# Cross-attention kernel: the score products of every head pair from the second batch on as 64-row, 128-token matmuls, two at a time in the row halves of the array

## Chip, cores and metric

One Trainium2 chip; the program runs on one of its cores. The metric is the device time of one execution in microseconds (us), of which the median of several runs is taken. Engines are named as in the profile: PE is the matmul side of TensorE, PEld its weight loads (LDWEIGHTS), DVE is VectorE, ACT is ScalarE, POOL is GpSimd, SP is SyncE.

## What is computed

32 batches of 512 tokens attend to 77 context keys each, with 16 heads of 64 dimensions, everything in float32:

```python
xs = layernorm(state, ln_gamma, ln_beta)
xc = layernorm(context, ln_gamma, ln_beta)
q = split_heads(xs @ Wq + bq)        # 512 -> 1024
k = split_heads(xc @ Wk + bk)
v = split_heads(xc @ Wv + bv)
scores = jnp.einsum('bhqd,bhkd->bhqk', q, k) * scale
attn = jax.nn.softmax(scores, axis=-1)
o = jnp.einsum('bhqk,bhkd->bhqd', attn, v)
out = o @ Wo + bo
return out + state
```

## The kernel before

**Stages.** A first block (to about 240 us) splits the weights into a high and a low part, projects all the context to keys and values and parks them in DRAM. The rest is the attention block (`attend`), a loop over the 32 batches: batch 0 and 1 are written out (`past` 0 and 1), batches 2 to 31 run in a hardware loop on each engine (`past` 2). A batch has 8 pairs of heads, and in each step p = 0 .. 7 every engine works on pairs at different stages.

**PE's order in a step.** `project_queries(b, p)` makes 12 matmuls of 128x128 weights and 512 columns (lines 38, 39 and 40: three passes over 4 chunks). Then come the scores of the pair before, p-1 (in step 0: pair 7 of the batch before). Then, in steps 1 and 2, `weigh_values` of the batch before (line 1115: 96 matmuls of 32 rows by 64 columns, seen as 192 records), and in steps 3 to 7 and 0 a share of the output projection of the batch before (`OUT_UNITS`, again lines 38 to 40, weights `o_s`). Step 6 holds `project_queries(b, 7)` too, so that step 7 begins with the scores of pair 6.

**Two forms of the scores.** A pair's scores are 512 tokens by 2 heads by 77 keys. The queries are the stationary operand, the keys stream. All of it is plain float32, and each such matmul leaves two LDWEIGHTS and two MATMUL records.

- The full form, `scores` (line 1102): 4 matmuls a pair, one for each 128 tokens: 128 rows (both heads), 128 tokens, and 154 moving columns of a key tile `k_s` whose off-diagonal halves are zero. 8 records. Bank h of `ps_s` holds tokens 256 h to 256 h + 255 of both heads, so the first bank is complete halfway.
- The form by head, `scores_by_head` (line 1085): 16 matmuls a pair: 64 rows (one head), 64 tokens, 77 moving columns. Head a lies in rows 64 a to 64 a + 63, and token half c goes to partitions 64 c to 64 c + 63 of the bank, so four neighbouring matmuls lie in the four quarters of the array. 32 records. Bank a holds head a, so both banks are complete at the end only.

`SPLIT_PAIRS` says which pairs go by head: none with `past` 0, pairs 0 to 3 with `past` 1, pairs 0 to 2 with `past` 2. That makes 94 pairs by head and 162 in the full form.

**Who waits.** Only two banks hold scores. DVE takes the maxima of a bank (line 892), ACT makes four exponentials a bank (line 1015), DVE the reciprocals (909), POOL divides (812). `scores` waits at its first matmul until the exponentials of the pair before are through with bank 0, and halfway for bank 1. By head, `scores_may_begin` waits for both; `project_queries` calls it ahead of its last three matmuls. `maxima`, `exponentials`, `reciprocals` and `divide` take a flag that says which layout the bank has; their instructions have the same count and the same size in both.

Of the kernel before, what the change touches and what calls it, by code (L numbers as in the profile page):

```python
# [30 lines left out]
P = 128  # L31
# [609 lines left out]
def attend(nc, sem, sb, banks, g):  # L641
# [21 lines left out]
    with ExitStack() as st:  # L663
# [43 lines left out]
        x_blocks = x_n[:, :, :].rearrange("p t d -> p (t d)").rearrange("p (j t k) -> p t j k", t=QT, k=SQ)  # L707
        x_turned = x_in[:, :, :].rearrange("p t d -> p (t d)").rearrange("p (c r e) -> p c r e", c=DC, r=QUADS)

        SPLIT_PAIRS = [0, 4, 3]  # L710

        def by_head(past, p):

# [81 lines left out]
        @block.gpsimd  # L795
        def _(pool):
            def residual(b, tiles):
                for t in tiles:
                    pool.wait_ge(x_reloaded, 16 * (b + 1))
                    pool.tensor_tensor(x_bo[:, t, :], x_bo[:, t, :], bo_b[:, :], ALU.add).then_inc(residual_ready, 1)  # L800

            def divide(b, p, heads):

                for h in range(2):
                    if heads:
                        pr = prob[:, p % 2, :, h, 0:KEYS]
                        rc = recip[:, p % 2, :, h]
                    else:
                        pr = prob[:, p % 2, 2 * h:2 * h + 2].rearrange("p t a k -> p (t a) k")[:, :, 0:KEYS]
                        rc = recip[:, p % 2, 2 * h:2 * h + 2].rearrange("p t a -> p (t a)")  # L810
                    pool.wait_ge(recip_ready, 2 * (PAIRS * b + p) + h + 1)
                    pool.tensor_tensor(pr, pr, rc[:, :, None].to_broadcast([P, 4, KEYS]), ALU.mult).then_inc(probs_ready, 1)  # L812

            pool.memset(k_s[:, :, :], 0.0).then_inc(keys_zeroed, 1)
            pool.memset(prob[:, :, :, :, KEYS:KP], 0.0).then_inc(probs_zeroed, 1)
            pool.memset(v_r[:, KB - 1], 0.0).then_inc(values_zeroed, 1)
            pool.wait_ge(bo_loaded, 16)

            def batch(b, past, last):
                if past >= 1:  # L820
                    divide(b - 1, 7, False)
                for p in range(1, PAIRS):
                    if p == 7 and past and not last:
                        x_low(pool, g, b + 1, range(DC // 2), x_split_g)
                    if p == 1 and not last:
                        x_inverse_deviation(pool, g, b + 1)
                    divide(b, p - 1, by_head(past, p - 1))
                    if p in (2, 3) and past >= 1:
                        residual(b - 1, [2 * p - 4, 2 * p - 3])

            batch(0, 0, False)
            batch(1, 1, False)
            with pool.Fori(2, B - 1) as b:
                batch(b, 2, False)
            batch(B - 1, 2, True)
            divide(B - 1, 7, False)
            residual(B - 1, range(QT))

        @block.vector
        def _(dve):  # L840
# [64 lines left out]
            def reciprocals(b, p, heads):  # L905
                for h in range(2):
                    dve.wait_ge(exp_ready, 2 * (PAIRS * b + p) + h + 1)
                    part = (p % 2, slice(0, QT), h) if heads else (p % 2, slice(2 * h, 2 * h + 2))
                    nc.vector.reciprocal(recip[:, *part], sums[:, *part]).then_inc(recip_ready, 1)  # L909
# [72 lines left out]
                batch(b, 2, False)  # L982
            batch(B - 1, 2, True)
            add_residual(B - 2, 2, False)
            maxima(B - 1, 7, False)
            transpose_probs(B - 1, 6, False)
            reciprocals(B - 1, 7, False)
            add_residual(B - 2, 3, False)
            transpose_probs(B - 1, 7, False)
            output_low(B - 1, 0, ps_end)  # L990
# [4 lines left out]
        @block.scalar  # L995
        def _(act):
            def query(b, p, first):
                j = PAIRS * b + p
                act.wait_ge(q_projected, j + 1)
                if not (first and p < 2):  # L1000
                    act.wait_ge(scores_ready, 2 * j - 2)
                nc.scalar.activation(q_s[:, p % 2, :].rearrange("d (t q i) -> d q t i", t=QT, q=QUADS),  # L1002
                                     ps_proj[p % 2][:, :].rearrange("d (q t i) -> d q t i", q=QUADS, t=QT),
                                     ACT.Identity, bias=bq_c[:, p:p + 1]).then_inc(q_ready, 1)

            def exponentials(b, p, first, heads):

                j = PAIRS * b + p
                if not (first and p < 2):
                    act.wait_ge(probs_transposed, j - 1)  # L1010
                for h in range(2):
                    act.wait_ge(max_ready, 2 * j + h + 1)
                    for n in range(4):
                        t, a = (n, h) if heads else (2 * h + n // 2, n % 2)
                        last = nc.scalar.activation(prob[:, p % 2, t, a, 0:KEYS], ps_s[h][:, n * KEYS:(n + 1) * KEYS], ACT.Exp,  # L1015
                                                    bias=neg_max[:, p % 2, t, a:a + 1],
                                                    accum_out=sums[:, p % 2, t, a:a + 1])
                    last.then_inc(exp_ready, 1)

            def output_high(b, half, ps_o=ps_o):  # L1020
                pairs = slice(half * HP, (half + 1) * HP)
                act.wait_ge(o_ready, HALVES * b + half + 1)
                for q in range(QUADS):
                    toks = slice(q * P, (q + 1) * P)
                    nc.scalar.activation(o_s[:, 0, pairs, toks], ps_o[q][:, :].rearrange("d (m s) -> d m s", m=HP),
                                         ACT.Copy).then_inc(o_hi, 1)

            def batch(b, past):
                for p in range(PAIRS):
                    one = None if past == 0 and p < 1 else (b - (p < 1), (p - 1) % PAIRS)  # L1030
                    if p < 7:
                        query(b, p, past == 0)
                    if p == 1 and past == 0:
                        act.wait_ge(probs_zeroed, 1)
                    if one:
                        exponentials(*one, past == 0, by_head(past, one[1]))
                    if p in (1, 2) and past >= 1:
                        output_high(b - 1, p - 1)
                    if p == 6:
                        query(b, 7, past == 0)  # L1040

            batch(0, 0)
            batch(1, 1)
            with act.Fori(2, B) as b:
                batch(b, 2)
            exponentials(B - 1, 7, False, False)
            output_high(B - 1, 0, ps_end)
            output_high(B - 1, 1)

        @block.tensor  # L1050
        def _(pe):
# [23 lines left out]
                    pe.wait_ge(keys_ready, 4 * b + 4)  # L1075
                pe.wait_ge(exp_ready, 2 * j)

            def scores_by_head(p):

                for t in range(QT):  # L1080
                    for a in range(2):
                        head, cols = slice(a * DH, (a + 1) * DH), slice(a * KEYS, (a + 1) * KEYS)
                        for c in range(2):
                            toks = slice(c * DH, (c + 1) * DH)
                            mm = nc.tensor.matmul(ps_s[a][toks, t * KEYS:(t + 1) * KEYS], query_tile(p, t)[head, toks],  # L1085
                                                  k_s[head, p, cols], start=True, stop=True)
                        if t == QT - 1:
                            mm.then_inc(scores_ready, 1)
# [72 lines left out]
            def batch(b, past):  # L1161
                for p in range(PAIRS):
                    one = None if past == 0 and p < 1 else (b - (p < 1), (p - 1) % PAIRS)
                    if p < 7 and not (past == 0 and p == 0):
                        project_queries(b, p, past == 0, one if one and by_head(past, one[1]) else None)
                    if one and by_head(past, one[1]):
                        scores_by_head(one[1])
                    elif one:
                        scores(*one, past == 0)
                    if p == 2 and past == 0:  # L1170
                        for c in range(DC):
                            transpose_second_x(c)
                    if p in (1, 2) and past >= 1:
                        weigh_values(b - 1, p - 1, past == 1)
                    if p == 0 and past >= 2:
                        output(b - 2, OUT_UNITS[0])
                    if p >= 3 and past >= 1:
                        output(b - 1, OUT_UNITS[p])
                    if p == 6:
                        project_queries(b, 7, past == 0)  # L1180
# [2 lines left out]
            batch(1, 1)  # L1183
            with pe.Fori(2, B) as b:
                batch(b, 2)
            scores(B - 1, 7, False)
            output(B - 2, OUT_UNITS[0])
            pe.wait_ge(v_loaded, 16 * V_DMAS * B)
            pe.wait_ge(exp_ready, 2 * PAIRS * B)
# [37 lines left out]
```

## Time and profile before

| | us |
|---|---|
| median of 3 runs | 2106.62 (2105.91 to 2108.54) |
| the profiled execution, own time | 2108.45 |
| its span, first to last instruction | 2106.1 |
| PE busy | 2083.1 (99%) |
| PEld busy | 1747.2 (83%) |
| DVE busy | 1281.8 (61%) |
| ACT busy | 1021.2 (48%) |
| POOL busy | 677.0 (32%) |

A MATMUL record reaches from its issue to its modelled end, and neighbours overlap. So the time of one is not its duration but the distance from its start to the start of the next. For a 512-column matmul the duration is 0.39 us and the distance 0.227 us.

### The profile page before, as it was taken

To read this page: it belongs to the slowest core of one execution; us is meant where nothing else is said; L and a number is where in the kernel's file an instruction comes from. 1 tells how busy PE (TensorE), PEld (TensorE's weight loads), DVE (VectorE), ACT (ScalarE), POOL (GpSimd) and SP (SyncE) were. 2 spreads that over 40 slices of the span, in tenths; PEclk is the share of its full clock that TensorE was granted. 3 is DMA by queue.
4 is the path that set the end of the run, shared out by engine and by line. 5 is a ranking of instruction groups with operands and counts; after the bars stand their busy time and mean duration, and the time that the engine had idled before them with its cause. 6 is when DMAs were issued, how large, how long until landed. Compare 5 with 4: busy or idle time off the path is not lost.

```text
span 2106.1 us, 63218 instructions
## 1 busy us (share of the span) xinstructions
PE 2083.1 (99%) x23822; PEld 1747.2 (83%) x23822; DVE 1281.8 (61%) x2730; ACT 1021.2 (48%) x4737; POOL 677.0 (32%) x793
## 2 busy tenths in 40 slices
PE   8999989999999999999999999999999999999999
PEld 7888868888888888888888888888888888888887
DVE  7333566666666666666666666666666666666643
ACT  3322255544555555555544555555555554555552
POOL 2000233333333333333333333333333333333331
PEclk9999999999999999999999999999999999999999
DMA  7342334343343444444343433443343343434421
GB/s 265 130 140 99 99 78 105 93 104 92 97 101 93 105 110 103 100 101 104 91 110 85 103 95 99 105 110 101 100 103 98 97 105 85 108 88 101 110 64 56
DMA packets 184723, 217.54 MB, mean 103 GB/s; under 512 B 51376, under 2 KB 113840, under 8 KB 184688
## 3 DMA queue, kind: packets, MB, share of 16 engines
q1 hardware_dynamic: 176144, 196.89, 36.6%
q10 hardware_dynamic: 8544, 20.19, 2.5%
q8 instruction: 22, 0.36, 0.1%
q14 instruction: 13, 0.11, 0.0%
HBM read 131.81 MB, written 53.74 MB: 88 GB/s over the span
## 4 chain that ended last, share of the span: by engine, by line
PE 97%; DVE 1%; ACT 1%; DMA 1%; issue 0%; SPq 0%; POOL 0%; ACTq 0%; DVEq 0%
PE bank L38 26%; PE bank L40 25%; PE bank L39 25%; PE bank L1115 9%; PE bank L1102 8%; PE bank L1085 3%; ACT prob L1015 1%; DMA x_in<-in_x 1%; PE bank L550 0%; DVE x_stats L136 0%; DVE o_s L173 0%; DVE x_s L181 0%; PE bank L1157 0%; PE bank L610 0%; DMA spare<-in_ctx 0%
## 5 line engine op out<-in xcount | busy, mean ns | idle before, releaser
L812 POOL TENSOR_TENSOR prob<-prob,recip 128x308 f32<-128x308 f32 x512 | 384.8, 762 | 1103.9 <-DVE recip L909 1103.9
L1015 ACT ACTIVATE prob<-bank,neg_max 128x77 f32<-128x77 f32 x2048 | 632.2, 335 | 209.1 <-DVE neg_max L892 209.0
L1002 ACT ACTIVATE q_s<-bank,bq_c 128x512 f32<-128x512 f32 x256 | 176.2, 688 | 686.0 <-PE bank L40 665.4
L1015 ACT ACTIVATION_READ_ACCUMULATOR prob<-bank,neg_max 128x1 f32 x2048 | 439.9, 215 | 0.0
L38 PE MATMUL bank<-wo_s,o_s 128*128 128x512 f32 x1024 | 421.5, 412 | 0.0
L892 DVE TENSOR_REDUCE neg_max<-bank 128x4 f32<-128x308 f32 x512 | 232.6, 475 | 288.3 <-PE bank L1102 258.9
L40 PE MATMUL bank<-wo_s,o_s 128*128 128x512 f32 x1024 | 400.2, 391 | 0.0
L39 PE MATMUL bank<-wo_s,o_s 128*128 128x512 f32 x1024 | 399.8, 390 | 0.0
L38 PE MATMUL bank<-x_s,wq_s 128*128 128x512 f32 x992 | 394.0, 397 | 3.8 <-ACT prob L1015 3.8
L40 PE MATMUL bank<-x_s,wq_s 128*128 128x512 f32 x992 | 386.4, 390 | 0.0
L39 PE MATMUL bank<-x_s,wq_s 128*128 128x512 f32 x992 | 386.3, 389 | 0.0
L902 DVE STREAM_TRANSPOSE pT_s<-prob 128x768 f32<-128x768 f32 x256 | 247.9, 968 | 0.6 <-POOL prob L812 0.6
L38 PEld LDWEIGHTS bank<-x_s,wq_s 128*128 128x128 f32 x992 | 186.1, 188 | 52.0 <-issue 15.3
L40 PEld LDWEIGHTS bank<-wo_s,o_s 128*128 128x128 f32 x1024 | 192.2, 188 | 43.7
L38 PEld LDWEIGHTS bank<-wo_s,o_s 128*128 128x128 f32 x1024 | 192.4, 188 | 37.4 <-issue 0.3
L39 PEld LDWEIGHTS bank<-wo_s,o_s 128*128 128x128 f32 x1024 | 192.7, 188 | 34.3
L40 PEld LDWEIGHTS bank<-x_s,wq_s 128*128 128x128 f32 x992 | 186.2, 188 | 39.9
L39 PEld LDWEIGHTS bank<-x_s,wq_s 128*128 128x128 f32 x992 | 186.3, 188 | 36.9
L909 DVE RECIPROCAL recip<-sums 128x4 f32<-128x4 f32 x512 | 84.0, 174 | 199.6 <-ACT prob L1015 186.0
L1102 PEld LDWEIGHTS bank<-k_s,q_s 128*128 128x128 f32 x1296 | 187.8, 189 | 19.4 <-issue 4.2
L1102 PE MATMUL bank<-k_s,q_s 128*128 128x154 f32 x1296 | 197.3, 294 | 4.4 <-ACT prob L1015 4.4
L1115 PE MATMUL bank<-pT_s,v_r 32*64 32x128 f32 x12288 | 193.8, 274 | 3.7 <-issue 2.8
(93 smaller groups left out, 2234.1 us busy)
## 6 DMA issues: line engine op xcount, KB each, us to landing
v_r<-v_scratch SPq DMA_DIRECT2D x128, 256.0 KB
x_bo<-in_x SPq DMA_DIRECT2D x32, 1024.0 KB, 5.8
out<-o_out SPq DMA_DIRECT2D x128, 256.0 KB, 2.1
x_in<-in_x SPq DMA_DIRECT2D x124, 256.0 KB, 4.1
x_n<-x_in SPq DMA_DIRECT2D x480, 64.0 KB, 2.0
k_in<-k_scratch SPq DMA_DIRECT2D x32, 308.0 KB, 3.2
v_scratch<-spare ACTq DMA_DIRECT2D x19, 512.0 KB, 3.1
k_scratch<-spare ACTq DMA_DIRECT2D x32, 256.0 KB, 2.0
```

Of the source, the lines that this page charges most:

```text
L38: nc.tensor.matmul(out, s_hi, m_hi, start=first, stop=False)
L39: nc.tensor.matmul(out, s_hi, m_lo, start=False, stop=False)
L40: return nc.tensor.matmul(out, s_lo, m_hi, start=False, stop=last)
L812: pool.tensor_tensor(pr, pr, rc[:, :, None].to_broadcast([P, 4, KEYS]), ALU.mult).then_inc(probs_ready, 1)
L892: nc.vector.tensor_reduce(neg_max[:, p % 2, :, h] if heads else neg_max[:, p % 2, 2 * h:2 * h + 2, :].rearrange("p t a -> p (t a)"), ps_s[ ...
L902: nc.vector.transpose(pT_s[:, p].rearrange("p t a k -> p (t a k)"), prob[:, p % 2].rearrange("p t a k -> p (t a k)")).then_inc(probs_trans ...
L909: nc.vector.reciprocal(recip[:, *part], sums[:, *part]).then_inc(recip_ready, 1)
L1002: nc.scalar.activation(q_s[:, p % 2, :].rearrange("d (t q i) -> d q t i", t=QT, q=QUADS), ps_proj[p % 2][:, :].rearrange("d (q t i) -> d q ...
L1015: last = nc.scalar.activation(prob[:, p % 2, t, a, 0:KEYS], ps_s[h][:, n * KEYS:(n + 1) * KEYS], ACT.Exp, bias=neg_max[:, p % 2, t, a:a + ...
L1085: mm = nc.tensor.matmul(ps_s[a][toks, t * KEYS:(t + 1) * KEYS], query_tile(p, t)[head, toks], k_s[head, p, cols], start=True, stop=True)
L1102: mm = nc.tensor.matmul(ps_s[h][:, (t % 2) * W2:(t % 2 + 1) * W2], query_tile(p, t), k_s[:, p, :], start=True, stop=True)
L1115: mm = nc.tensor.matmul(banks[q][a * DH:(a + 1) * DH, s * P:(s + 1) * P].rearrange("d (t i) -> d t i", t=QT), v_r[rows, j, p, a, :], pT_s[ ...
```

## The change

Every pair from batch 1 on is made by `scores_by_head`, also pair 7 of batch 0, which is made in step 0 of batch 1. The function gets a count of token parts: with 2 it is the form of before, with 1 it makes 8 matmuls a pair of 64 rows, 128 tokens and 77 moving columns (16 records), head 0 in the upper and head 1 in the lower row half. 2 is used for two pairs of batch 1 only (steps 5 and 6, pairs 4 and 5). In steps 0 and 7, where no projection call carries the wait, `scores_may_begin` stands right ahead of the scores. The other engines take the by-head layout for all of these pairs.

```diff
-        SPLIT_PAIRS = [0, 4, 3]
+        SPLIT_PAIRS = [0, 8, 8]
...
-                    divide(b - 1, 7, False)
+                    divide(b - 1, 7, by_head(past, 7))
...
-            exponentials(B - 1, 7, False, False)
+            exponentials(B - 1, 7, False, by_head(2, 7))
...
-            def scores_by_head(p):
+            def scores_by_head(p, parts=1):
 
                 for t in range(QT):
                     for a in range(2):
                         head, cols = slice(a * DH, (a + 1) * DH), slice(a * KEYS, (a + 1) * KEYS)
-                        for c in range(2):
-                            toks = slice(c * DH, (c + 1) * DH)
+                        for c in range(parts):
+                            toks = slice(c * P // parts, (c + 1) * P // parts)
                             mm = nc.tensor.matmul(ps_s[a][toks, t * KEYS:(t + 1) * KEYS], query_tile(p, t)[head, toks],
                                                   k_s[head, p, cols], start=True, stop=True)
...
                     if one and by_head(past, one[1]):
-                        scores_by_head(one[1])
+                        if p in (0, PAIRS - 1):
+                            scores_may_begin(*one)
+                        scores_by_head(one[1], 2 if past == 1 and p in (5, 6) else 1)
...
-            scores(B - 1, 7, False)
+            scores_may_begin(B - 1, 7)
+            scores_by_head(7)
```

## Rows read from the trace of the kernel before

**Rows 1.** The page: busy time, granted clock, and the chain that ended last.
```profile
PE 2083.1 (99%) x23822; PEld 1747.2 (83%) x23822; DVE 1281.8 (61%) x2730; ACT 1021.2 (48%) x4737; POOL 677.0 (32%) x793
PEclk9999999999999999999999999999999999999999
PE 97%; DVE 1%; ACT 1%; DMA 1%; issue 0%; SPq 0%; POOL 0%; ACTq 0%; DVEq 0%
```
**Rows 2.** Two batches of the loop by windows: busy time of each engine.
```profile
core 0: us, PE busy (x) PEld busy (x) DVE busy (x) ACT busy (x) POOL busy (x), PEclk, DMA share, GB/s
408.64:468.20 59.56, 59.56 (x836) 50.25 (x841) 38.90 (x85) 31.25 (x150) 20.71 (x24) 1.00 0.43 103
```
**Rows 3.** Groups of instructions by shape: both forms of the scores.
```profile
L1102 PE MATMUL bank<-k_s,q_s 128*128 128x154 f32 x1296 | 197.3, 294 | 4.4 <-ACT prob L1015 4.4
L1085 PE MATMUL bank<-k_s,q_s 64*64 64x77 f32 x3008 | 72.6, 234 | 0.0
L1102 PEld LDWEIGHTS bank<-k_s,q_s 128*128 128x128 f32 x1296 | 187.8, 189 | 19.4 <-issue 4.2 <-ACT prob L1015 2.9
L1085 PEld LDWEIGHTS bank<-k_s,q_s 64*64 64x64 f32 x3008 | 57.6, 133 | 33.3 <-issue 33.3
```
**Rows 4.** Timeline, a full pair: start, us, engine, line, operation, count.
```profile
802.67 0.39 PE L40 MATMUL bank<-x_s,wq_s 128*128 128x512 f32 x1
802.90 1.21 PE L1102 MATMUL bank<-k_s,q_s 128*128 128x154 f32 x8
803.84 0.50 PE L38 MATMUL bank<-wo_s,o_s 128*128 128x512 f32 x1
804.18 0.39 PE L39 MATMUL bank<-wo_s,o_s 128*128 128x512 f32 x1
...
850.32 0.39 PE L40 MATMUL bank<-x_s,wq_s 128*128 128x512 f32 x1
...
851.83 0.39 PE L39 MATMUL bank<-wo_s,o_s 128*128 128x512 f32 x1
```
**Rows 5.** Timeline, a by-head pair between 512-column matmuls.
```profile
824.36 0.39 PE L40 MATMUL bank<-x_s,wq_s 128*128 128x512 f32 x1
824.67 0.61 PEld L1085 LDWEIGHTS bank<-k_s,q_s 64*64 64x64 f32 x32 [0.35 <-issue]
824.67 0.76 PE L1085 MATMUL bank<-k_s,q_s 64*64 64x77 f32 x32
825.37 0.19 PEld L38 LDWEIGHTS bank<-wo_s,o_s 128*128 128x128 f32 x1
825.37 0.50 PE L38 MATMUL bank<-wo_s,o_s 128*128 128x512 f32 x1
825.71 0.40 PE L39 MATMUL bank<-wo_s,o_s 128*128 128x512 f32 x1
```
**Rows 6.** Timeline, narrow windows: the first records of a by-head pair.
```profile
811.24 0.39 PE L40 MATMUL bank<-x_s,wq_s 128*128 128x512 f32 x1
811.56 0.30 PE L1085 MATMUL bank<-k_s,q_s 64*64 64x77 f32 x4
811.56 0.15 PEld L1085 LDWEIGHTS bank<-k_s,q_s 64*64 64x64 f32 x4 [0.35 <-issue]
811.62 0.29 PEld L1085 LDWEIGHTS bank<-k_s,q_s 64*64 64x64 f32 x12
```
**Rows 7.** Line 1085: the first four matmuls, then 16 in mid-pair (ns min/median/max).
```profile
L1085 PE MATMUL bank<-k_s,q_s x4: 277/278/278, 811.6 to 811.6; 64*64 64x77 f32 x4
...
L1085 PE MATMUL bank<-k_s,q_s x16: 227/227/227, 811.9 to 812.1; 64*64 64x77 f32 x16
```
**Rows 8.** Line 38: the first matmul after that by-head pair at 825.37.
```profile
L38 PE MATMUL bank<-wo_s,o_s x1: 504/504/504, 825.4 to 825.4; 128*128 128x512 f32 x1
```
**Rows 9.** Line 1115: the first eight matmuls of a stage, then its later ones.
```profile
L1115 PE MATMUL bank<-pT_s,v_r x8: 318/318/318, 812.3 to 812.3; 32*64 32x128 f32 x8
...
L1115 PE MATMUL bank<-pT_s,v_r x160: 267/268/317, 812.7 to 815.0; 32*64 32x128 f32 x160
```
**Rows 10.** First block: four float32 transposes on the timeline, and their durations by line.
```profile
195.09 0.60 PE L550 MATMUL bank<-ident,spare 128*128 128x128 f32 x4
...
L550 PE MATMUL bank<-ident,spare x12: 270/272/272, 183.2 to 195.4; 128*128 128x128 f32 x12
```
**Rows 11.** Timeline: the last of the exponentials of pair 2, the scores of pair 3.
```profile
828.98 0.24 ACT L1015 ACTIVATION_READ_ACCUMULATOR prob<-bank,neg_max 128x1 f32 x1
831.66 1.21 PE L1102 MATMUL bank<-k_s,q_s 128*128 128x154 f32 x8
```
**Rows 12.** Timeline: scores and exponentials of pair 5, then the scores of pair 6.
```profile
846.07 1.21 PE L1102 MATMUL bank<-k_s,q_s 128*128 128x154 f32 x8
846.79 1.00 DVE L892 TENSOR_REDUCE neg_max<-bank 128x4 f32<-128x308 f32 x2 [1.69 <-PE bank L1102]
847.31 0.33 ACT L1015 ACTIVATE prob<-bank,neg_max 128x77 f32<-128x77 f32 x1 [0.27 <-DVE neg_max L892]
849.63 0.24 ACT L1015 ACTIVATION_READ_ACCUMULATOR prob<-bank,neg_max 128x1 f32 x1
850.54 1.21 PE L1102 MATMUL bank<-k_s,q_s 128*128 128x154 f32 x8
```
**Rows 13.** Waits, the whole span: waited for, us in total, times, longest.
```profile
PEld bank L1085 <- issue: 33.3, 95, 0.4
PE bank L1102 <- ACT prob L1015: 4.4, 9, 1.7
PE bank L38 <- ACT prob L1015: 3.8, 2, 3.4
```

More of the change, by code:

```diff
@@ L835, in _ @@
             batch(B - 1, 2, True)
-            divide(B - 1, 7, False)
+            divide(B - 1, 7, by_head(2, 7))
             residual(B - 1, range(QT))
@@ L984, in _ @@
             add_residual(B - 2, 2, False)
-            maxima(B - 1, 7, False)
+            maxima(B - 1, 7, by_head(2, 7))
             transpose_probs(B - 1, 6, False)
-            reciprocals(B - 1, 7, False)
+            reciprocals(B - 1, 7, by_head(2, 7))
             add_residual(B - 2, 3, False)
```

## Prediction

> **What bounds the kernel.** I read the page first: PE is busy for 99% of the span, the granted clock is at its upper level (2.4 GHz) in all 40 slices, and the chain that ended last is PE for 97% [rows 1]. Then the windows: inside the loop a batch takes 59.56 us and PE is busy for all of it, while DVE has 38.90 and ACT 31.25 us [rows 2]. Then the waits: in the whole span PE waited 4.4 and 3.8 us for exponentials, in few places, and 33.3 us are 95 gaps of 0.35 us ahead of the by-head pairs for which nothing else is to blame [rows 13]. So PE's own sequence sets the end, and each us that it gains or loses is one of the total. What must be priced is one pair of scores on PE in its three forms: full, quarters (by head now) and halves (by head after). The last isn't in the trace.
>
> **How I price a pair.** From the start of the last 512-column matmul ahead of it to the start of the second one behind it; the rest of that stretch is the same in all forms. Full: 804.18 - 802.67 = 1.51 us, and 851.83 - 850.32 = 1.51 [rows 4]. Quarters: 825.71 - 824.36 = 1.35 us [rows 5]. In ns the start times of the 150 full pairs of the loop give 1.505 to 1.511, mean 1.508, and those of the 30 pairs 2 give 1.353; the rows show the first kind twice and the second once.
>
> **What the 1.51 holds.** 8 records begin within 1.21 - 0.294 = 0.916 us, so 0.131 a record [rows 3, 4]; 8 x 0.131 = 1.05, and 2 x 0.23 for the neighbours. The full form enters and leaves without a gap.
>
> **What the 1.353 holds** [rows 5 to 8]. Step by step:
> - 0.227: the L40 matmul streams.
> - 0.09 emptying: L40 starts at 811.24 and streams to 811.47, the first load starts at 811.56.
> - 0.051 first load: the first four matmuls are listed 2 ns after their loads and last 278 ns instead of 227. So they sat 51 ns for 64 columns of weights.
> - 7 rounds. The 32 matmuls take 0.76 in all. Less the last one's 0.227, the first load and 0.020 in which four neighbours follow each other, that is 0.462, so 0.066 a round of four. The full form's 154 columns in 0.131 are 0.85 ns a column, which makes 0.0655 for 77; the loads of 0.051 fit below it.
> - 0.084 for the last round: 0.020 of issue and 0.064 of streaming.
> - 0.10 emptying to L38's load at 825.37, then 0.107 of load: L38 lasts 504 ns where its later neighbours last 0.40 [rows 5, 8]. This is the load of 128 columns, for which nothing streamed.
> - 0.234: L38 streams. The sum is 1.355.
>
> **Two facts decide.** First, a load of 128 columns takes 0.107 us and one of 64 columns 0.051; the duration of the load records agrees, 189 against 133 ns, 56 ns for 64 columns [rows 3, 7, 8]. Rows of the array do not matter: the 32-row loads of line 1115 also cost 318 - 267 = 51 ns for 64 columns [rows 9]. Second, the next load of a part of the array starts only when the matmul before it has started: the second group of loads begins at 811.62, 0.06 behind the first [rows 6], just when the first matmuls begin to stream. So a round takes the longer of one load and one stream. In the full form that is the stream (154 columns, 0.131 against 0.107). In halves it is 77 columns, 0.064, against a load of 128 columns, 0.107: **the load is longer, and the halves run at its pace.** Loads of different parts do lie beside each other (eight in line 1115 all end after 51 ns [rows 9]), so the two halves share one round. The nearest row with 128-column loads back to back is that of the transposes: (0.60 - 0.272)/3 = 0.109 a matmul [rows 10] (0.272 us is the record of one). I take 0.109. The bounds of this unknown are 0.066 (the quarters' round) and 0.131 (the full form's, also with 128-column loads).
>
> The Trainium skill, "TensorE: Matmul & The Clock Gate", section "LDWEIGHTS (loading the stationary operand)", says the same of loads: the time goes by the columns (P / 1.2 ns, 107 for 128) and not by the rows. The trace agrees, with 107 and 51 ns.
>
> **A pair in halves**, against quarters: first load 0.107 instead of 0.051 (+0.056); seven rounds of 0.109 instead of 0.0666 (+0.297); two neighbours instead of four (-0.014). That is +0.339, so 1.692 from mark to mark. Against the full form it is 1.692 - 1.508 = +0.184. The matmul count falls (16 records instead of 32), but the count was not what the quarters were waiting for.
>
> **Which pairs change.**
> - Quarters to halves: pairs 0 to 3 of batch 1 and pairs 0 to 2 of batches 2 to 31: 94 x 0.339 = 31.9 us. Two of each three are followed by line 1115, which empties the array on its own; that part is the same in both forms, and the difference stands.
> - Full to halves: pair 7 of batch 0, pair 6 of batch 1, five a batch in the loop (150), the last pair: 153 x 0.184 = 28.2 us.
> - Full to quarters: pairs 4 and 5 of batch 1: 2 x (1.353 - 1.508) = -0.3 us.
>
> Sum +59.7 us; 3 x 0.339 + 5 x 0.184 = 1.94 of it in each batch of the loop, 59.56 to 61.50.
>
> **The moved waits, at nothing.** In steps 3 to 6 the wait for both banks now stands three matmuls (0.68 us) ahead of the scores; behind it are queued the last chunk of the projection and all that follows. The least room there is in step 4: the exponentials end at 829.22 and the scores start at 831.66, 2.44 us later [rows 11]. The tightest place is step 7, pair 6, which follows pair 5 by 4.47 us. There the exponentials end at 849.87 and the scores start at 850.54: 0.67 to spare [rows 12]. By head the first maximum can't start halfway: it starts about 1.23 us behind the start of the unit instead of 0.72 (846.79 - 846.07), so the exponentials end 0.51 later. The next unit comes 0.19 later, and its first load another 0.09. That leaves 0.44 us. The cover is thin but holds; if it went, up to 0.3 us in 31 places, 9 us, would be added. DVE, ACT and POOL do the same instructions, and their later start is hidden under the same work as now: in the loop they are idle for a third of the time or more [rows 2]. SP's DMAs are not moved past anything.
>
> **Execution and median.** The profiled execution took 2108.45 us, its span is 2106.1. 2108.45 + 59.7 = 2168.2. It stands 1.8 above the median of the three runs, so I expect a median of 2166.4 us.
>
> **Rivals.**
> 1. *The stream sets the pace* (0.066 a round). This is what the change is built on if array parts are worth what their number says: two heads at once, each half as many columns. Then halves cost 1.353 + 0.056 - 0.014 = 1.395, so -0.113 against full and +0.042 against quarters: -17.3 + 3.9 - 0.3 = -13.7 us, giving 2092.9: **faster**. It decides from the point where a load of 128 columns is hidden in 0.066 us, for instance because a tile holds two sets of weights ahead or a half-array load runs at double pace. For it: four or eight matmuls at once are seen in the trace. Against it: the 107 ns at L38, the 51 ns for 32 rows, and the start of the second loads. Chance 0.10. The Trainium skill, "TensorEngine Tiling (Array Packing)", section "Theoretical Speedup", has this rule: a contraction of 64 or less makes up to two times.
> 2. *The halves' loads don't lie beside each other.* Then a round takes 2 x 0.107, so 7 x 0.105 more a pair and 0.107 once: +0.84 x 247 pairs = +208 us, 2374. For it: no row has two 128-column loads at once. Against it: the eight loads of line 1115. Chance 0.03.
> 3. *The wait at step 7 binds*: the forecast plus up to 9 us, 2175. Chance 0.10, inside my range.
> 4. *Loads hidden in part*, a round of 0.072 to 0.077: 247 x 7 x 0.008 makes up the 13.7 us, no change. Chance 0.02.
>
> **How the numbers follow.** The forecast holds with 0.75, and 0.10 more with the wait on top. A round of 0.107 gives 2163, one of 0.115 gives 2177, the bound of 0.131 would give 2204. The range from 2154 to 2186 is ten us below the first and ten above the second and leaves out the rivals 1 and 2 and rounds beyond 0.12: 0.8 within. A measurement of this kernel can tell about 0.2% (4 us) from no change. Faster: rival 1, 0.10. Same: 0.02. Slower: 0.88.
>
> **What the profile would show.** Line 1085 with 3952 records of 64*128 and 64 of 64*64, line 1102 with 56. A pair of halves as one piece of 16 records and 1.10 us (0.107 + 7 x 0.109 + 0.007 + 0.227); in rival 1 it would be 0.81. Its first two matmuls last about 334 ns, its load records about 189, and the load of the second round starts 0.107 behind the first. A batch takes 61.5 us. The wait list has no wait of PE for exponentials in the loop; if step 7 shows one, rival 3 is right. The prediction is wrong if the rounds are 0.066, or if a gap in front of lines 38 or 1115 is other than 0.09 to 0.10.

## The result and the profile after

| | before | after |
|---|---|---|
| median | 2106.33 us (4 runs, 2105.91 to 2108.54) | 2166.31 us (4 runs, 2164.72 to 2167.59) |
| profiled execution: time, span | 2108.45, 2106.1 us | 2164.72, 2162.8 us |

The ratio is 1.0283 (95% interval 1.0267 to 1.0299): the change costs 60 us, between the medians, and 56.7 us between the spans of the two traces. The forecast was 2166.4 us.

The page after; PE is as full as in [rows 1], only with longer work:

```profile
PE 2139.7 (99%) x23590; PEld 1752.7 (81%) x23590; DVE 1270.2 (59%) x2730; ACT 1021.6 (47%) x4737; POOL 677.3 (31%) x793
PEclk9999999999999999999999999999999999999999
PE 96%; DVE 2%; ACT 1%; DMA 0%; issue 0%; POOL 0%; SPq 0%; ACTq 0%; DVEq 0%
```

The groups of instructions by shape that answer to [rows 3]:

```profile
L1085 PE MATMUL bank<-k_s,q_s 64*128 64x77 f32 x3952 | 276.6, 279 | 1.5 <-ACT prob L1015 1.5
L1085 PEld LDWEIGHTS bank<-k_s,q_s 64*128 64x128 f32 x3952 | 239.9, 187 | 88.5 <-issue 88.5
L1102 PE MATMUL bank<-k_s,q_s 128*128 128x154 f32 x56 | 9.8, 305 | 4.0 <-ACT prob L1015 4.0
L1085 PE MATMUL bank<-k_s,q_s 64*64 64x77 f32 x64 | 1.5, 234 | 0.0
```

The counts are those of the 247 pairs of halves, 2 of quarters and 7 in the full form. The load record has kept the length of a 128-column load, 187 ns, although only 64 rows are loaded.

The timeline of a pair of halves between 512-column matmuls (it answers to [rows 5]), with its loads:

```profile
836.99 0.39 PE L40 MATMUL bank<-x_s,wq_s 128*128 128x512 f32 x1
837.31 1.12 PE L1085 MATMUL bank<-k_s,q_s 64*128 64x77 f32 x16
838.36 0.50 PE L38 MATMUL bank<-wo_s,o_s 128*128 128x512 f32 x1
838.69 0.39 PE L39 MATMUL bank<-wo_s,o_s 128*128 128x512 f32 x1
...
837.30 0.97 PEld L1085 LDWEIGHTS bank<-k_s,q_s 64*128 64x128 f32 x16 [0.35 <-issue]
```

From mark to mark that is 838.69 - 836.99 = 1.70 us; in ns, 1.704 at all of the places between such matmuls. Half the matmuls of the quarters take 1.12 instead of 0.76 us. The first two and twelve later ones of another pair (ns min/median/max):

```profile
L1085 PE MATMUL bank<-k_s,q_s x2: 331/332/332, 823.5 to 823.5; 64*128 64x77 f32 x2
...
L1085 PE MATMUL bank<-k_s,q_s x12: 272/272/332, 823.5 to 824.1; 64*128 64x77 f32 x12
```

The first pair of matmuls lasts 332 ns, 105 more than the 227 of a quarters matmul without a wait [rows 7]: the load of 128 columns. The later ones last 272 and not 227: each begins, by its record, 45 ns before its weights are there. In the quarters, where loads are hidden, no later one does that. The 16 loads start within 0.97 - 0.188 = 0.782 us. They are eight rounds of two, so seven lie between the first and the last, (0.782 - 0.006) / 7 = 0.111 us each (from load to load the first two take 0.109, the others 0.111 or 0.112; 0.112 is used below).

One batch of the loop by windows, before and then after:

```profile
408.64:466.20 57.56, 57.56 (x713) 48.34 (x712) 37.06 (x81) 29.88 (x144) 20.71 (x24) 1.00 0.41 100
```
```profile
406.40:465.98 59.58, 59.58 (x705) 48.71 (x705) 36.70 (x81) 29.88 (x144) 20.72 (x24) 1.00 0.38 97
```

A batch went from 57.56 to 59.58 us: +2.02. The one window in [rows 2], 59.56 us, is batch 2, the first that the hardware loop runs. It has a wait of its own (1.28 us ahead of line 1115) and is 2 us longer than the batches that follow.

The waits from 410 us on have no PE wait for exponentials, only the emptying of the array in front of each pair, 0.35 us:

```profile
PEld bank L1085 <- issue: 79.9, 227, 0.4
```

And the tight place, pair 6, to compare with [rows 12]:

```profile
860.66 0.86 DVE L892 TENSOR_REDUCE neg_max<-bank 128x4 f32<-128x308 f32 x2 [2.92 <-PE bank L1085]
...
863.50 0.23 ACT L1015 ACTIVATION_READ_ACCUMULATOR prob<-bank,neg_max 128x1 f32 x1
864.18 0.97 PEld L1085 LDWEIGHTS bank<-k_s,q_s 64*128 64x128 f32 x16 [0.35 <-issue]
```

The exponentials end at 863.73 and the scores start at 864.18: 0.45 us to spare, where 0.44 had been worked out.

### The profile page after: what moved, and what is told of

It is laid out like the page before. It is cut to its first block, busy times and chain, and to the rows that moved or that the text cites. A ratio compares the mean times of both kernels' runs of the same rounds, so it can differ in the third digit from the quotient of the medians.

```text
span 2162.8 us, 62754 instructions
## 1 busy us (share of the span) xinstructions
PE 2139.7 (99%) x23590; PEld 1752.7 (81%) x23590; DVE 1270.2 (59%) x2730; ACT 1021.6 (47%) x4737; POOL 677.3 (31%) x793
## 4 chain that ended last, share of the span: by engine, by line
PE 96%; DVE 2%; ACT 1%; DMA 0%; issue 0%; POOL 0%; SPq 0%; ACTq 0%; DVEq 0%
PE bank L38 27%; PE bank L40 24%; PE bank L39 24%; PE bank L1085 12%; PE bank L1115 9%; ACT prob L1015 1%; PE bank L550 0%; DMA x_in<-in_x 0%; DVE x_stats L136 0%; DVE o_s L173 0%; DVE x_s L181 0%; DVE neg_max L892 0%; DMA spare<-in_ctx 0%; DVE c_stats L378 0%; DVE o_s L916 0%
## 5 line engine op out<-in xcount | busy, mean ns | idle before, releaser
L892 DVE TENSOR_REDUCE neg_max<-bank 128x4 f32<-128x308 f32 x512 | 220.4, 471 | 385.8 <-PE bank L1085 385.1
L1085 PEld LDWEIGHTS bank<-k_s,q_s 64*128 64x128 f32 (+1 forms) x4016 | 241.1, 187 | 89.2 <-issue 89.2
L1085 PE MATMUL bank<-k_s,q_s 64*128 64x77 f32 (+1 forms) x4016 | 278.1, 279 | 1.5 <-ACT prob L1015 1.5
```

The costliest lines, as they stand in the source:

```text
L892: nc.vector.tensor_reduce(neg_max[:, p % 2, :, h] if heads else neg_max[:, p % 2, 2 * h:2 * h + 2, :].rearrange("p t a -> p (t a)"), ps_s[ ...
```

## The experiments

The theory (A): a round takes the longer of one load and one stream in each part of the array, and in halves that is the load of 128 columns. Against it stand: the stream sets the pace (C); two neighbours in the row halves are slow whatever they load (D); load and stream of a part add up in part (E); the loss sits in the waits that moved, or in the later start of DVE. "Mark to mark" is as in the prediction: from the start of the last 512-column matmul ahead of the pair to the start of the second one behind it. Three runs (39 keys, 64 tokens, quarters with 39 keys) leave part of the scores out, so their times price a step and are not those of a usable kernel.

### Fewer keys in the halves

```diff
-                        head, cols = slice(a * DH, (a + 1) * DH), slice(a * KEYS, (a + 1) * KEYS)
+                        head, cols = slice(a * DH, (a + 1) * DH), slice(a * KEYS, a * KEYS + 39)
...
-                            mm = nc.tensor.matmul(ps_s[a][toks, t * KEYS:(t + 1) * KEYS], query_tile(p, t)[head, toks],
+                            mm = nc.tensor.matmul(ps_s[a][toks, t * KEYS:t * KEYS + 39], query_tile(p, t)[head, toks],
```

> The changed kernel, but each score matmul of the half form (and of the two pairs of quarters) streams 39 of the 77 keys: half of the scores is left out, everything else stays. Theory A (a round of the halves takes the load of 128 columns, 0.107 to 0.112 us): the seven rounds stay as they are, only the stream of the last round is shorter by 0.03 us in each of 249 pairs: 2158. Theory C (the stream sets the round): each of 8 rounds is shorter by 0.03 us or more: 2166 - 249 x 8 x 0.032 = 2102 or below.

Measured 2156.07 us (4 runs), 1.0238 (1.0222 to 1.0253) of the kernel before. The timeline of a pair:

```profile
834.10 0.39 PE L40 MATMUL bank<-x_s,wq_s 128*128 128x512 f32 x1
834.42 1.09 PE L1085 MATMUL bank<-k_s,q_s 64*128 64x39 f32 x16
835.44 0.50 PE L38 MATMUL bank<-wo_s,o_s 128*128 128x512 f32 x1
835.78 0.40 PE L39 MATMUL bank<-wo_s,o_s 128*128 128x512 f32 x1
```

Half of the streaming is gone and the pair is shorter by 0.03 us (1.672 instead of 1.704), just the last stream. The rounds still take 0.112 us. The stream doesn't set the round: C falls.

### The keys streamed twice

```diff
-                            mm = nc.tensor.matmul(ps_s[a][toks, t * KEYS:(t + 1) * KEYS], query_tile(p, t)[head, toks],
-                                                  k_s[head, p, cols], start=True, stop=True)
+                            mm = nc.tensor.matmul(ps_s[a][toks, t * KEYS:(t + 2) * KEYS].rearrange("s (r k) -> s r k", r=2), query_tile(p, t)[head, toks],
+                                                  k_s[head, p, cols][:, None, :].to_broadcast([DH, 2, KEYS]), start=True, stop=True)
```

> The changed kernel, but each score matmul streams its 77 keys twice (154 columns); the second copy lands where the next token block or nobody reads, so the scores stay. Theory A (a round is the longer of load and stream): the stream of 154 columns is 0.131 us, longer than the load, so a round goes from 0.112 to 0.131: 7 x 0.019 in the rounds and 0.066 for the last stream, 0.20 us in each of 247 pairs: +49 us, 2215. Theory E (load and stream of one part follow each other in part, a round is stream + 0.045): 8 x 0.066 = 0.52 us a pair, +130 us, 2296.

Measured 2220.57 us (4 runs), 1.0547 (1.053 to 1.0565).

```profile
853.50 0.39 PE L40 MATMUL bank<-x_s,wq_s 128*128 128x512 f32 x1
853.82 1.32 PE L1085 MATMUL bank<-k_s,q_s 64*128 64x154 f32 x16
855.07 0.50 PE L38 MATMUL bank<-wo_s,o_s 128*128 128x512 f32 x1
855.41 0.40 PE L39 MATMUL bank<-wo_s,o_s 128*128 128x512 f32 x1
```

1.907 us from mark to mark, 0.20 more than the halves, as A has it. With 154 columns the round is 0.131: load and stream lie beside each other, and the longer one counts. E, with 0.52, falls. Twice the streaming costs 54 us, half of it saves 10, so the load hands over to the stream somewhere between 77 and 154 columns. An estimate from 0.85 ns a column and a round of 0.112 us puts it near 130; no run lies there.

### Loads of 64 columns, two at a time

This is an edit on top of the kernel of the section on quarters everywhere, further down, with its placing of the waits; the edits shift line 1085 to 1093.

```diff
-                        for c in range(parts):
+                        for c in range(1):
...
-                        scores_by_head(one[1], 2 if past == 1 and p in (5, 6) else 1)
+                        scores_by_head(one[1], 2)
```

> Only the first of the two token parts of the quarters is made, so a pair is 8 matmuls (16 records) of 64 rows, 64 tokens and 77 columns, two at a time in the row halves: as many matmuls as in the changed kernel, with loads of 64 instead of 128 columns; the scores of half the tokens are left out. The waits stand as in the kernel with quarters everywhere. Theory A: first load 0.051, rounds of 0.066: 1.339 us a pair from mark to mark, 155 x (1.339 - 1.508) - 94 x 0.014 = -27.5 us: 2079. Theory D (two neighbours in the row halves take 0.11 us a round whatever is loaded, for instance since only two parts are at work): 1.65 us a pair, 2156.

Measured 2090.03 us (4 runs), 0.9928 (0.9913 to 0.9943).

```profile
819.60 0.39 PE L40 MATMUL bank<-x_s,wq_s 128*128 128x512 f32 x1
819.92 0.75 PE L1093 MATMUL bank<-k_s,q_s 64*64 64x77 f32 x16
820.60 0.50 PE L38 MATMUL bank<-wo_s,o_s 128*128 128x512 f32 x1
820.94 0.40 PE L39 MATMUL bank<-wo_s,o_s 128*128 128x512 f32 x1
```

The pair takes 1.340 us (1.339 expected): as many records as in the changed kernel, 0.36 us faster by the width of the load. D falls. The total is 11 us above the expectation. About 4.8 of it is a trail behind the pair, told of under quarters everywhere. Another 1.4 lie in batches 1 and 2: they took 124.1 us together, with a stretch at half the clock in batch 2, against 124.3 in the kernel before, where the pairs' prices alone would make them 1.6 shorter. The rest, some 5 us, is not accounted for; the four executions are themselves 4.7 us apart.

### Head 0 first, then head 1

```diff
-                for t in range(QT):
-                    for a in range(2):
+                for a in range(2):
+                    for t in range(QT):
```

> The changed kernel with the two outer loops of the score function exchanged: the four token blocks of head 0 first (8 records in the upper row half), then those of head 1. Same matmuls, same loads. Theory A (a load waits for the matmul before it in its own part of the array, loads of different parts lie beside each other): 16 rounds instead of 8, 8 x 0.112 - 0.007 = +0.89 us in each of 247 pairs: +220 us, 2386. If all loads shared one way in, and two neighbours in a round were served one after the other, nothing would change: 2166.

Measured 2293.65 us (2 runs), 1.0891 (1.0871 to 1.0911).

```profile
873.42 0.39 PE L40 MATMUL bank<-x_s,wq_s 128*128 128x512 f32 x1
873.74 1.62 PE L1085 MATMUL bank<-k_s,q_s 64*128 64x77 f32 x16
875.29 0.50 PE L38 MATMUL bank<-wo_s,o_s 128*128 128x512 f32 x1
875.63 0.40 PE L39 MATMUL bank<-wo_s,o_s 128*128 128x512 f32 x1
...
873.73 1.48 PEld L1085 LDWEIGHTS bank<-k_s,q_s 64*128 64x128 f32 x16 [0.35 <-issue]
```

2.213 us, +0.51 and not +0.89: the expectation was too high, and not by a small amount, while "nothing would change" is refuted too. The start times within a pair tell why. The records don't say in which half of the array they lie; that is read from their spacing, and from the loads, which fall into two series of eight. The first matmuls follow each other at 0.112 us (in ns from the first: 0, 171, 283, 394, 506): one part of the array alone runs at the pace of its load. At 510 ns the first load for the other half begins and its matmul is listed at 512, while head 0 has three more to do (618, 729, 841); until then both halves work at 0.112, and head 1 ends alone (906, 1018, 1129, 1241, 1353). So 12 rounds instead of 8, where I had counted 16: four more rounds of 0.112 and what the first load adds make the 0.51, in 247 pairs 126 us (127 between the medians). The loads of a part follow each other at 0.112 and those of two parts lie beside each other, as A says; what I had wrong was that the second head would begin only behind the whole first one. Why it begins at 510 ns and not earlier or later no run shows.

### Quarters everywhere

```diff
+        if ready and c == DC - 1:
+            ready()
...
-                        if p in (0, PAIRS - 1):
-                            scores_may_begin(*one)
-                        scores_by_head(one[1], 2 if past == 1 and p in (5, 6) else 1)
+                        scores_by_head(one[1], 2)
...
-                        project_queries(b, 7, past == 0)
+                        project_queries(b, 7, past == 0, late=(b, 6) if by_head(past, 6) else None)
...
+                        scores_may_begin(*late)
+                        mm = nc.tensor.matmul(ps_proj[p % 2][:, :], wq_s[:, 1, c, cols], x_hl[:, 0, c, :], start=False, stop=True)
...
-            scores_by_head(7)
+            scores_by_head(7, 2)
```

The first two lines stand in the projection of pair 0, where `ready` is the wait for the banks.

> Every pair from batch 1 on in quarters (64 rows, 64 tokens, two token parts), so no 128-column load is left in the scores. For the form to fit, the wait for the banks stands ahead of the last matmul of the projection of pair 7 (for pair 6) and inside the projection of pair 0 (for pair 7). Theory A, the pace is set by the longer of one load and one stream: a pair of quarters costs 1.353 us from mark to mark at every place, so 155 pairs gain 0.155 each on the kernel before: -24 us, 2082. Theory B, the gain of quarters holds only for pairs 0 to 2, because further pairs by head make PE wait for exponentials (step 7): a wait of 0.1 to 0.5 us in each of 31 batches, 2086 to 2098. If only the half form's two waits in steps 0 and 7 made the change slow and not the loads, this kernel is at about 2106 or above.

Measured 2088.18 us (5 runs), 0.9917 (0.9904 to 0.9931): **18 us faster than the kernel before** and 78 faster than the changed one. It is the fastest complete kernel here.

```profile
817.64 0.39 PE L40 MATMUL bank<-x_s,wq_s 128*128 128x512 f32 x1
817.96 0.76 PE L1093 MATMUL bank<-k_s,q_s 64*64 64x77 f32 x32
818.65 0.50 PE L38 MATMUL bank<-wo_s,o_s 128*128 128x512 f32 x1
818.99 0.40 PE L39 MATMUL bank<-wo_s,o_s 128*128 128x512 f32 x1
819.23 0.40 PE L40 MATMUL bank<-wo_s,o_s 128*128 128x512 f32 x1
819.47 0.40 PE L38 MATMUL bank<-wo_s,o_s 128*128 128x512 f32 x1
```

All places between 512-column matmuls in the loop cost 1.353 (pair 6: 1.349), and the loop of the trace has no wait of PE for exponentials: 0.49 us are left in step 7. So B isn't what keeps 6 us of the 24 back. Most of it is a trail that my marks cut off: from the second 512-column matmul behind a pair of quarters on, they follow each other at 240, 235, 233, 236, 224, 231, 236, 228, 232 and 231 ns before they settle at 227, in sum 0.056 us too long. In the kernel before the sum is 0.057 behind the quarters too, but 0.015 behind a full pair in three places and 0.038 in two. Over the five pairs that changed form that makes 0.14 us a batch: 57.56 - 5 x 0.155 + 0.14 = 56.93, and the batch is 56.93. In 31 batches that is some 4.4 of the 6 us; the rest is not traced down. The trail isn't a matter of quarters: it is 0.026 behind halves, 0.019 behind halves with 39 keys, and 0.057 again behind halves with 154 columns and behind halves with head after head. Why these matmuls are slow no run shows.

### Quarters with fewer keys

The edit of the run with 39 keys above, on the kernel with quarters everywhere (the output is cut to 39 columns as there).

```diff
-                        head, cols = slice(a * DH, (a + 1) * DH), slice(a * KEYS, (a + 1) * KEYS)
+                        head, cols = slice(a * DH, (a + 1) * DH), slice(a * KEYS, a * KEYS + 39)
```

> Quarters for all pairs from batch 1 on, streaming 39 of 77 keys; half of the scores is left out. In quarters the stream of 77 columns (0.066 us) is longer than the load of 64 columns (0.051). Theory A: with 39 columns the load takes over, rounds of about 0.052 instead of 0.066, and the last stream 0.033 shorter: 7 x 0.014 + 0.033 = 0.13 us less in each of 249 pairs than with all keys: -33 us. If nothing but the stream counted, a round would be 0.033: 8 x 0.033 = 0.26 us a pair, -66 us.

Measured 2062.45 us (4 runs), 0.9795 (0.9779 to 0.9812), 25.7 less than quarters with all keys.

```profile
808.19 0.39 PE L40 MATMUL bank<-x_s,wq_s 128*128 128x512 f32 x1
808.50 0.67 PE L1093 MATMUL bank<-k_s,q_s 64*64 64x39 f32 x32
809.11 0.50 PE L38 MATMUL bank<-wo_s,o_s 128*128 128x512 f32 x1
809.45 0.40 PE L39 MATMUL bank<-wo_s,o_s 128*128 128x512 f32 x1
```
```profile
L1093 PE MATMUL bank<-k_s,q_s x32: 225/225/246, 808.5 to 809.0; 64*64 64x39 f32 x32
```

The pair is at 1.259, 0.094 less (pair 6 is at 1.300). The gain is smaller than the expected 0.13, and the rounds are why: from the second round on, the groups of four start 0.058 us apart, not 0.052, so seven rounds save 7 x 0.008 = 0.06 instead of 0.10, and the last stream gives its 0.033. The first four records last 246 ns with the 51 of the first load in them, so 195 without a wait. The later ones last 225: each begins 30 ns before its weights are there, as in the halves. So the load sets the pace of quarters too once the stream is short. In both forms a round at the pace of the load is 7 ns longer than the first load alone (58 against 51, 112 against 105).

### The two parts of the change alone

Halves only for the 94 pairs that went by head before, as an edit on the kernel before:

```diff
-                        for c in range(2):
-                            toks = slice(c * DH, (c + 1) * DH)
+                        for c in range(1):
+                            toks = slice(0, P)
```

> One part of the change alone: the kernel before with its 94 by-head pairs (pairs 0 to 3 of batch 1, 0 to 2 of the others) in halves instead of quarters; the other 162 stay in the full form. Theory A with the round of 0.112 seen after the change: 94 x 0.351 = +33 us, 2139. If the loss were in the pairs that left the full form (their later first maximum, the waits in steps 0 and 7), this kernel would be near 2106.

Measured 2142.28 us (4 runs), 1.0174 (1.0157 to 1.0191). Had the loss sat in the pairs that left the full form, this would have stayed near 2106. Halves only for the pairs that were in the full form, as an edit on the changed kernel:

```diff
-                        scores_by_head(one[1], 2 if past == 1 and p in (5, 6) else 1)
+                        scores_by_head(one[1], 2 if one[1] < (4 if past == 1 else 3) or past == 1 and p in (5, 6) else 1)
```

> The other part alone: the changed kernel with pairs 0 to 2 (0 to 3 in batch 1) back in quarters, so that 153 pairs go from the full form to halves. Theory A: 153 x 0.196 = +30 us, 2136. Both parts together should make the whole change, 33 + 30 = 63 us, of which the changed kernel shows 60; what is missing should be in batches 1 and 2, where the kernel before waited longer and at half the clock.

Measured 2142.51 us (4 runs), 1.0176 (1.0159 to 1.0193). In the loop the parts add up: a batch takes 58.59 us in the first and 58.55 in the second, +1.03 and +0.99 on 57.56, together the 2.02 of the change. The whole executions don't: 36.5 + 36.7 = 73 between the medians, and 31.8 + 32.6 = 64 between the spans of the traces, against 60 and 57. So the rest is outside the steady loop.

### Both kernels traced again

> The kernel before, traced a second time. The batches of the loop should be 57.56 us again. If what is missing between the two parts alone (36.5 and 36.7 us) and the whole change (60) lies in how single executions pass batches 1 and 2 (waits at the start of the pipeline, and stretches at half the clock after them), these two batches are not the 64.7 and 59.6 us of the first trace again, but differ by some us, with another count of half-clock stretches. If they are the same to 0.1 us, the difference belongs to the form of the scores in batch 1.

> The changed kernel, traced a second time, for the same question: batches of 59.58 us in the loop; batches 1 and 2 other than 61.5 and 60.8 us if single executions differ there, the same to 0.1 us if they do not.

2107.64 and 2164.78 us, spans 2105.8 and 2162.9. Batches 1 and 2 together, from the scores of pair 0 of batch 1 to those of batch 3, by windows: the kernel before, its second trace, the changed kernel, its second trace.

```profile
284.34:408.64 124.30, 118.71 (x1449) 98.98 (x1448) 76.40 (x170) 59.88 (x288) 42.64 (x50) 0.97 0.36 89
```
```profile
282.67:407.14 124.47, 118.86 (x1450) 98.86 (x1449) 76.57 (x170) 59.88 (x288) 42.66 (x50) 0.97 0.35 89
```
```profile
284.08:406.40 122.32, 119.27 (x1441) 96.72 (x1441) 74.78 (x169) 59.88 (x288) 42.70 (x50) 1.00 0.34 86
```
```profile
284.30:406.91 122.61, 119.38 (x1442) 96.87 (x1441) 74.70 (x169) 59.87 (x288) 42.71 (x50) 1.00 0.35 86
```

The single batches differed from trace to trace (64.74 and 59.56, then 63.08 and 61.39 before; 61.53 and 60.79, then 61.68 and 60.93 after), but the sum came out alike in the two traces of a kernel: 124.4 before, 122.5 after. The slower scores make these two batches 1.9 us shorter, where the pairs alone would make them 3.5 us longer. The granted clock shows a part of it: 0.97 and 1.00. In the first trace of the kernel before, PE stood for 3.38 us ahead of a projection in batch 1, and the clock fell from 2.4 to 1.2 GHz behind it; after, it stood for 1.30 us and the clock stayed. (In the second traces that wait is 2.76 and 1.34 us.) The stage of line 1115 behind it, before and after:

```profile
293.66 0.47 PE L38 MATMUL bank<-x_s,wq_s 128*128 128x512 f32 x1 [3.38 <-ACT prob L1015]
296.58 5.29 PE L1115 MATMUL bank<-pT_s,v_r 32*64 32x128 f32 x192 [0.93 <-DVE o_s L916]
```
```profile
291.70 0.47 PE L38 MATMUL bank<-x_s,wq_s 128*128 128x512 f32 x1 [1.30 <-ACT prob L1015]
294.61 2.98 PE L1115 MATMUL bank<-pT_s,v_r 32*64 32x128 f32 x192 [0.93 <-DVE o_s L916]
```

2.1 us of waiting and 2.3 us of half clock make 4.4 of the 5.4 us. In both kernels with one part of the change alone a half-clock stretch lies in batch 2, and one or more lie in or just ahead of batch 1, so the parts didn't get this gift and the two traces of the whole did. The clock's share of it is not a lasting property of the changed kernel: both its traces have a mean granted clock of 1.000, but three more of its executions have 0.998, 0.998 and 0.999, about what the kernel before has (0.997 to 0.999), so their clock fell too. Those of the first part alone have 0.996 to 0.998. That fits the medians, which show 2.7 us less than the pairs' prices (60.0 against 62.7) where the spans of the traces show 5.6 to 6.0 less. Why the wait is shorter after the change wasn't tried.

## Why the prediction held, and where it didn't

- **PE's sequence sets the end, and all of a pair's price counts.** Held in the loop: 99% busy after, and a batch grew by 2.02 us where the pairs' own prices make 3 x 0.351 + 5 x 0.196 = 2.03.
- **The load of 128 columns paces the halves.** Held, and shown by four runs: fewer columns streamed change nothing in the round, with 154 columns the stream sets it (0.131), loads of 64 columns give back 0.36 us a pair, and one half of the array alone has the same round of 0.112.
- **The price of a round.** Mis-sized by 2 to 3 ns: 0.111 to 0.112 where the transposes had given 0.109. The seven rounds took 0.775 and not 0.763, so a pair of halves costs 1.704 and not 1.692; +0.351 against quarters and +0.196 against the full form (whose mean is 1.509 rather than 1.508, worth 0.1 us in all). That is 33.0 + 30.0 - 0.3 = 62.7 us instead of 59.7. The gap of 0.09 us in front of line 38, a sign that was named, stayed: the last pair of records starts 0.85 behind 837.31, holds 0.045 of waiting and streams for 0.065, and line 38's load comes at 838.36.
- **Batches 1 and 2.** The step that prices all pairs alike, those of the loop and those of batches 1 and 2, failed there: +3.5 us of price, but -1.9 measured. The forecast had no term for waits and a fallen clock at the start of the pipeline that slower scores would cover. With it, 62.7 - 5.4 = 57.3, against 56.7 and 57.1 between the spans. The medians keep 2.7 us of the 5.4, since the clock fell in other executions of the changed kernel. So that 2166.4 and 2166.3 lie so close is luck in part: two misses of opposite sign, +3.0 in the price and -2.7 in the early batches, cancel.
- **The length of a batch.** 59.56 is batch 2 and was taken for a batch of the loop; those are 57.56, and 59.58 after, not 61.5. The difference, which is what the forecast used, was forecast at 1.94.
- **The moved waits at nothing.** Held: no wait in the loop, 0.45 us to spare in step 7 where 0.44 was worked out. Rival 3 falls.
- **Rival 1**, the doubled pace, falls with the same rounds. The rule of the Trainium skill ("TensorEngine Tiling (Array Packing)", "Theoretical Speedup", up to two times for a contraction of 64) holds here only for the stream (both heads in 0.066 a round in the run with loads of 64 columns, against 0.131 in the full form), which was not what a round waited for. What the Trainium skill says of a load ("TensorE: Matmul & The Clock Gate", "LDWEIGHTS (loading the stationary operand)"), that its columns count and not its rows, is what decides: 105 ns for 64 rows by 128 columns. **Rival 2**, halves whose loads don't lie beside each other, falls with the two first matmuls that both last 332 ns. **Rival 4**, a round of 0.072 to 0.077, falls with the 0.112.

## What to carry to other kernels

In a run of small matmuls that each load new weights, price a round by the longer of the weight load and the stream in each part of the array. Cutting the stationary operand along rows leaves the load as long as it was while the stream gets shorter, so it pays only where the moving side is the longer one; cutting it along columns shortens the load too, and here four quarters gave 1.353 us where two halves gave 1.704. In a loop of small matmuls, let neighbours go to different parts of the array: the same 16 records took 0.51 us more when one half came after the other. And a time of the whole says little on single terms: early batches with waits of their own can hide some us either way.

## What the runs showed of the hardware

- A 128-column load for 64 rows holds back the first matmul for 105 ns, a 64-column load for 51 (278 - 227). In steady rounds at the pace of the load these become 0.112 and 0.058 us, and a 128-column load alone in one half has the same 0.112.
- PE didn't work through a pair strictly one part of the array after the other: with head 1 behind head 0 in the program, head 1's first load began at 510 ns, when five of head 0's eight records had started, and then both ran at once (read from the spacing, as the records don't name the part).
- The start of a matmul's record can lie ahead of its weights by 45 ns in the halves; the stated duration (272 against 227 ns) then holds a wait and not work. In quarters with 39 columns it is 30 ns.
- Behind a pair of quarters ten distances between 512-column matmuls lie between 224 and 240 ns instead of 227, 0.056 us too long in all; behind other forms the trail is 0.006 to 0.057 us. The reason stays open.
- After a wait of 3.38 us in batch 1 the granted clock went from 2.4 to 1.2 GHz, and a stage that takes 2.98 us at the upper level took 5.29. After waits of 1.30 and 1.34 us in the same place it stayed. The length of a wait alone doesn't decide it: near 249 us it fell behind a wait of 1.68 us in the kernel before and stayed behind waits of 1.94 and 1.98 us in the two traces of the changed one.
